# Queries' inverse norms in the exponential's scale, keys scaled alone

## The edit

Only the keys in `t1` are multiplied by their inverse norms. The queries go unscaled into the transposes and the scores. Since a query's inverse norm is one positive number for a row of scores, it is applied in the exponential, as its scale; the maximum of the unscaled scores (`smax`) is multiplied by the same number, and by -1, to give the bias (`nmax`). The sum of squares becomes two reductions, keys first, and the power becomes two operations of 8 columns, keys first, each with its own semaphore. The semaphore behind the sums still counts both reductions, and the clamp that follows covers all 16 sums. The exponential waits for the scaled maxima.

```diff
@@ -816,6 +816,7 @@
         qT = sb("qT", [P, HEADS // 2, P])
         kT = sb("kT", [P, B, HEADS // 2, 2, P])
         v = sb("v", [P, B, 2, INNER])
+        smax = sb("smax", [P, HEADS])
         nmax = sb("nmax", [P, HEADS])
         psm = sb("psm", [P, HEADS])
         rsm = sb("rsm", [P, HEADS])
...
@@ -1074,7 +1077,7 @@
                 project(b, 2, bank).then_inc(v_ps, 1)
 
             def qkT(l, t, b, bank):
-                pe.wait_ge(qk_final, done(l, t, b))
+                pe.wait_ge(k_final, done(l, t, b))
                 for n in range(HEADS):
                     mm = nc.tensor.transpose(psum[:, bank + n // 4, (n % 4) * P:(n % 4 + 1) * P], t1[:, b, n * P:(n + 1) * P], ident[:])
                 mm.then_inc(qkT_ps, 1)
...
@@ -1313,7 +1316,7 @@
                 nc.scalar.copy(qT[:].rearrange("p c n -> p (c n)"), psum[:, bank, :]).then_inc(qT_kept, 1)
 
             def exps(l, t, b, half):
-                act.wait_ge(max_found, 2 * done(l, t, b) - 1 + half)
+                act.wait_ge(max_scaled, 2 * done(l, t, b) - 1 + half)
                 before = done(l, t, b) - 1
                 if half == 0 and not (isinstance(before, int) and before == 0):
 
...
@@ -1321,7 +1324,7 @@
                 for n in range(4 * half, 4 * half + 4):
                     h = HEAD_AT[n]
                     one = probs[:, n].rearrange("p s j -> p (s j)")
-                    a = nc.scalar.activation(one, one, ACT.Exp, bias=nmax[:, n:n + 1], scale=-1.0, accum_out=psm[:, h:h + 1])
+                    a = nc.scalar.activation(one, one, ACT.Exp, bias=nmax[:, h:h + 1], scale=rn[:, b, h:h + 1], accum_out=psm[:, h:h + 1])
                 a.then_inc(exp_done, 1)
 
             def keep_pT(l, t, b):
...
@@ -1447,7 +1450,10 @@
 
             def sum_squares(l, t, b):
                 dve.wait_ge(squares, done(l, t, b))
-                nc.vector.tensor_reduce(ss[:, b], sq[:].rearrange("p (h d) -> p h d", d=DH), AX.X, ALU.add).then_inc(sumsq_raw, 1)
+                for j in (1, 0):
+                    a = nc.vector.tensor_reduce(ss[:, b, j * HEADS:(j + 1) * HEADS], sq[:, j * INNER:(j + 1) * INNER].rearrange("p (h d) -> p h d", d=DH),
+                                                AX.X, ALU.add)
+                a.then_inc(sumsq_raw, 1)
                 dve.wait_ge(sumsq_raw, done(l, t, b))
                 nc.vector.tensor_scalar(ss[:, b], ss[:, b], 1e-24, None, ALU.max).then_inc(sumsq, 1)
 
...
@@ -1455,12 +1461,12 @@
                 dve.wait_ge(rot_parts, done(l, t, b))
                 nc.vector.tensor_tensor(t1[:, b], t1[:, b], t2[:], ALU.add).then_inc(rot_sum, 1)
 
-            def scale_qk(l, t, b):
-                dve.wait_ge(rnorm, done(l, t, b))
+            def scale_k(l, t, b):
+                dve.wait_ge(rnorm_k, done(l, t, b))
                 dve.wait_ge(rot_sum, done(l, t, b))
-                v1 = t1[:, b].rearrange("p (h d) -> p h d", d=DH)
-                rb = rn[:, b].rearrange("p (h o) -> p h o", o=1).broadcast_to((P, 2 * HEADS, DH))
-                nc.vector.tensor_tensor(v1, v1, rb, ALU.mult).then_inc(qk_final, 1)
+                v1 = t1[:, b, INNER:2 * INNER].rearrange("p (h d) -> p h d", d=DH)
+                rb = rn[:, b, HEADS:2 * HEADS].rearrange("p (h o) -> p h o", o=1).broadcast_to((P, HEADS, DH))
+                nc.vector.tensor_tensor(v1, v1, rb, ALU.mult).then_inc(k_final, 1)
 
             def keep_kT(l, t, b, bank):
                 dve.wait_ge(qkT_ps, done(l, t, b))
...
@@ -1474,9 +1480,14 @@
                     dve.wait_ge(pT_ps, 2 * before)
                 dve.wait_ge(scores_ps, 2 * done(l, t, b) - 1 + half)
                 for n in range(4 * half, 4 * half + 4):
+                    h = HEAD_AT[n]
                     a = nc.vector.tensor_tensor_reduce(probs[:, n].rearrange("p s j -> p (s j)"), psum[:, n // 2, (n % 2) * 256:(n % 2 + 1) * 256],
-                                                       mask[:, kind, :], -1.0, -NEG, ALU.add, ALU.min, accum_out=nmax[:, n:n + 1])
+                                                       mask[:, kind, :], 1.0, NEG, ALU.add, ALU.max, accum_out=smax[:, h:h + 1])
                 a.then_inc(max_found, 1)
+                dve.wait_ge(max_found, 2 * done(l, t, b) - 1 + half)
+                dve.wait_ge(rnorm_q, done(l, t, b))
+                nc.vector.scalar_tensor_tensor(nmax[:, 4 * half:4 * half + 4], smax[:, 4 * half:4 * half + 4], -1.0, rn[:, b, 4 * half:4 * half + 4],
+                                               ALU.mult, ALU.mult).then_inc(max_scaled, 1)
 
             def keep_pT(l, t, b):
                 dve.wait_ge(pT_ps, 2 * done(l, t, b))
...
@@ -1644,7 +1655,8 @@
 
             def qk_norm(l, t, b):
                 pool.wait_ge(sumsq, done(l, t, b))
-                nc.gpsimd.tensor_tensor(rn[:, b], ss[:, b], mhalf[:], ALU.pow).then_inc(rnorm, 1)
+                nc.gpsimd.tensor_tensor(rn[:, b, HEADS:2 * HEADS], ss[:, b, HEADS:2 * HEADS], mhalf[:, 0:HEADS], ALU.pow).then_inc(rnorm_k, 1)
+                nc.gpsimd.tensor_tensor(rn[:, b, 0:HEADS], ss[:, b, 0:HEADS], mhalf[:, 0:HEADS], ALU.pow).then_inc(rnorm_q, 1)
 
             def row(l, t, b, first, edge):
                 if not first:
```

More of the change, by code:

```diff
@@ L862, in layers_block @@
         sumsq_raw = sem("sumsq_raw")
-        rnorm = sem("rnorm")
+        rnorm_k = sem("rnorm_k")
+        rnorm_q = sem("rnorm_q")
         rot_sum = sem("rot_sum")
-        qk_final = sem("qk_final")
+        k_final = sem("k_final")
         qkT_ps = sem("qkT_ps")
@@ L870, in layers_block @@
         max_found = sem("max_found")
+        max_scaled = sem("max_scaled")
         exp_done = sem("exp_done")
@@ L1553, in start @@
                 rotate_same(l, 0, 1, 6)
-                scale_qk(l, 0, 0)
+                scale_k(l, 0, 0)
                 keep_kT(l, 0, 0, 3)
@@ L1577, in step @@
                     gated(l, t - 1, 0)
-                scale_qk(l, t, 1)
+                scale_k(l, t, 1)
                 if g >= 1:
@@ L1606, in step @@
                     rotate_same(l, t + 1, 1, 6)
-                    scale_qk(l, t + 1, 0)
+                    scale_k(l, t + 1, 0)
                 normalise_o(l, t, 1, 5)
```

## What the kernel has to compute

```python
q = l2norm(q) * qs                 # t / clip(norm(t), 1e-12), per head
k = l2norm(k) * ksc
q, k = rotary_xpos(q, k)           # q*cos*scale + rotate_half(q)*sin*scale; k with 1/scale
...
bq = q.reshape(b, h, w, WINDOW, d) * QK_SCALE      # windows of 128
bk, bv = (look_around(bk), look_around(bv))        # own and preceding window: 256 keys
sim = jnp.einsum('bhwid,bhwjd->bhwij', bq, bk)
sim = jnp.where(mask, -jnp.finfo(sim.dtype).max, sim)
attn = jax.nn.softmax(sim, axis=-1)
out = jnp.einsum('bhwij,bhwjd->bhwid', attn, bv)
```

## The kernel as it stood

| | |
|---|---|
| time, median of 3 | 2027.36 us (2024.81 to 2027.77) |
| the profiled execution: time, span | 2025.67 us, 2023.8 us |
| TensorE matmul busy | 1794.9 us (89%) |
| VectorE busy | 1434.2 us (71%) |
| ScalarE busy | 828.6 us (41%) |
| GpSimd busy | 545.3 us (27%) |
| power of the sums, 128x16 (L1647) | 64 times, mean 3805 ns |
| exponential, 128x256 (L1324) | 512 times, mean 497 ns |
| mask and maximum, 128x256 (L1477) | 512 times, mean 420 ns |

### Profiler output for the unedited kernel

How to read it: one execution, slowest core, us unless ns; L and a number is a source line. 1 busy time by engine, 2 the same in 40 slices (tenths; PEclk the granted TensorE clock), 3 DMA queues, 4 the chain that set the end, 5 groups by cost and what they waited for, 6 DMA issues and landing times.

```text
span 2023.8 us, 36232 instructions
## 1 busy us (share of the span) xinstructions
PE 1794.9 (89%) x13890; PEld 1543.6 (76%) x13890; DVE 1434.2 (71%) x3432; ACT 828.6 (41%) x1994; POOL 545.3 (27%) x399
## 2 busy tenths in 40 slices
PE   4889889888589999999999998999999999999997
PEld 4677777777468888778788877788878887787886
DVE  3687877877567667777766677767777777777772
ACT  1111111112045455545545554454554555455542
POOL 0323432443122222222222222222223222222320
PEclk8788888887789999999999999999999999999998
DMA  6000000000210000000000001110000000000000
GB/s 188 19 7 12 12 11 6 12 11 11 60 35 4 4 5 3 4 4 5 4 4 5 4 3 48 45 48 15 20 14 14 21 14 14 14 21 14 14 15 29
DMA packets 44508, 40.13 MB, mean 20 GB/s; under 512 B 10092, under 2 KB 42880, under 8 KB 44336
## 3 DMA queue, kind: packets, MB, share of 16 engines
q1 hardware_dynamic: 43248, 36.76, 6.0%
q10 hardware_dynamic: 1088, 1.05, 0.2%
HBM read 25.22 MB, written 8.39 MB: 17 GB/s over the span
## 4 chain that ended last, share of the span: by engine, by line
PE 38%; DVE 15%; DMA 7%; POOL 7%; issue 6%; ACT 1%; POOLq 0%; DVEq 0%; SPq 0%
PE psum L1141 13%; PE psum L1063 7%; DMA hs<-x 7%; POOL rn L1647 6%; PE psum L1124 5%; PE psum L1089 4%; PE psum L1079 3%; PE psum L1117 3%; DVE t L1463 2%; DVE t L1430 2%; DVE ss L1450 2%; DVE t L1441 2%; DVE t L1442 1%; DVE x L1543 1%; DVE probsT L1483 1%
## 5 line engine op out<-in xcount | busy, mean ns | idle before, releaser
L1647 POOL TENSOR_TENSOR rn<-ss,mhalf 128x16 f32<-128x16 f32 x64 | 243.5, 3805 | 746.4 <-DVE ss L1452 746.4
L1324 ACT ACTIVATE probs<-probs,nmax 128x256 f32<-128x256 f32 x512 | 253.5, 497 | 161.5 <-DVE nmax L1477 161.5
L1141 PE MATMUL psum<-h2T,w 128*114 128x256 f32 (+1 forms) x2304 | 307.3, 288 | 1.4 <-DVE h2T L1530 1.4
L1063 PE MATMUL psum<-wqkv,hT 128*128 128x512 f32 x1152 | 301.1, 407 | 4.7 <-DVE hT L1421 4.7
L1141 PEld LDWEIGHTS psum<-h2T,w 128*114 128x114 f32 (+1 forms) x2304 | 281.7, 177 | 8.9 <-issue 5.3
L1063 PEld LDWEIGHTS psum<-wqkv,hT 128*128 128x128 f32 x1152 | 209.0, 190 | 56.8 <-issue 10.6
L1477 DVE CUSTOM_DVE_ANT_0 probs<-psum,mask 128x256 f32<-128x256 f32 x512 | 182.0, 420 | 37.5 <-PE psum L1089 37.1
L1536 DVE SCALAR_TENSOR_TENSOR hid<-psum,b,gate 114x256 f32<-114x256 f32 x192 | 92.8, 484 | 157.8 <-ACT gate L1351 157.7
L1351 ACT ACTIVATE gate<-psum,b 114x256 f32<-114x256 f32 x192 | 91.4, 476 | 219.0 <-PE psum L1141 213.0
L1151 PE MATMUL psum<-w,hid 114*128 114x256 f32 (+1 forms) x768 | 174.7, 383 | 1.7 <-DVE hid L1536 1.2
L1151 PEld LDWEIGHTS psum<-w,hid 114*128 114x128 f32 (+1 forms) x768 | 143.4, 190 | 31.0 <-issue 10.3
(11 more groups left out here) (143 smaller groups left out, 3189.2 us busy)
## 6 DMA issues: line engine op xcount, KB each, us to landing
raw<-in_wqkv SPq DMA_DIRECT2D x3, 1536.0 KB, 6.4
x<-in_x SPq DMA_DIRECT2D x32, 128.0 KB, 2.0
tab<-in_tables SPq DMA_DIRECT2D x2, 2048.0 KB, 11.1
x_scratch<-f_x SPq DMA_DIRECT2D x16, 256.0 KB, 2.1
x1t<-x_scratch SPq DMA_DIRECT2D x16, 256.0 KB, 4.1
out<-x SPq DMA_DIRECT2D x16, 256.0 KB, 4.0
hs<-x SPq DMA_DIRECT2D x64, 63.5 KB
raw<-in_w SPq DMA_DIRECT2D x2, 1364.0 KB, 9.0
```

Source lines behind the costliest of these rows:

```text
L1063: mm = nc.tensor.matmul(psum[:, bank, :], hT[:, b, a, c, 1 - c:1 - c + P], wqkv[:, m, c, j * INNER:(j + 1) * INNER], start=(n == 0), stop= ...
L1141: mm = nc.tensor.matmul(psum[0:n, UP_BANK[r], g * 256:(g + 1) * 256], w1[:, m, c, f0:f0 + n], h2T[:, a, c, :], start=(k == 0), stop=(k == 5))
L1324: a = nc.scalar.activation(one, one, ACT.Exp, bias=nmax[:, n:n + 1], scale=-1.0, accum_out=psm[:, h:h + 1])
L1647: nc.gpsimd.tensor_tensor(rn[:, b], ss[:, b], mhalf[:], ALU.pow).then_inc(rnorm, 1)
```

## Timing with the edit

The kernel now needs 1.7% less time.

The changed kernel takes 1990.61 us (median of 4 runs, 1983.44 to 1992.66), against 2026.16 us before in the same series. The ratio is 0.983, 95% interval 0.9804 to 0.9856: 36 us faster, a gain of 1.7% that is clear of the spread of the runs but smaller than 2%. The profiled execution took 1988.99 us, with a span of 1987.1 us.

The account below looks back on a forecast made before the run. The prediction took the kernel to be bound by TensorE, which works without a break except where a neighbour comes late. From 2027.4 us, less 48 for earlier transposes, plus 1 for leaks, it forecast about 1980 us, range 1970 to 1996.

Parts of the forecast that it names:

- The main term: Once a step, ahead of the next tile's batch 0 transposes: they start 1.5 us earlier, 32 x 1.5 = 48 us.
- The power of 8 columns: On GpSimd, the first power of each step: 2.1 us by a line through one column (0.55) and 16 (3.81).
- The keys' factors: Ahead of VectorE's scaling: they come at about 1215.8, before the rotation ends at 1216.45 as the last thing awaited.
- the strongest case against: GpSimd's power time mostly fixed, two of 3.8 us each, layer norm's power 1 us later: 2043 us; chance of slower 0.03.
- A scale read from a tile costs the exponential nothing: In ScalarE's exponentials: assumed that taking the scale from a tile adds no time, 0 us.
- all that leaks: Over the whole kernel: an allowance of 1 us in all for losses, added to the forecast time.
- The added operation on the maxima: On VectorE ahead of each half's exponentials: operation and wait cost 0.3 us, nearly all taken up by ScalarE's 0.27 idle.

## Review

### Why the prediction was right, and where it missed

The main cause of the 36 us gained is the earlier power for the keys. At the end of each of the 32 steps TensorE's transposes of the next tile's queries and keys waited for VectorE's scaling, and that for GpSimd's power; the wait was 53.8 us in all and fell to 6.4. With the power put back to one operation of 16 columns, and all else as changed, this wait was 46.0 us and the kernel took 2030.94 us instead of 1990.61. Scaling half the columns helped less, and reading the exponential's scale from a tile gave about 17 us back.

- **The main term, transposes 1.5 us earlier in each step and 48 us in all: right in its mechanism, a little small.** The wait fell by 47.4 us. With one part undone at a time, the layers (the stretch from the first power to the last, in one profiled execution each) became 40.7 us longer with the single power and 14.2 us longer with the scaling over all columns; together 54.9. With both in and the scale constant, the layers were 53.9 us shorter than before (1370.7 against 1424.6).
- **The power of 8 columns: estimated 2.1 us, measured 2.54 in the steps.** The line was drawn through 0.55 us for one column and 3.81 for 16, but the 3.81 held some 0.9 us that do not depend on the columns. At the start of the layers 16 columns took 2.90 us and 8 took 1.64, and a line through 0.55 and 2.90 gives 1.65; the last section shows what the 0.9 goes with.
- **The keys' factors 0.65 us before the end of VectorE's rotation (a product of batch 1's that stands ahead of the scaling in its program), which would then be the last thing awaited: just missed.** The power was 0.44 us longer than estimated, and it started 1.31 us ahead of that product instead of 1.63, most of it because the longer exponentials hold up TensorE and VectorE ahead of the sums (1.56 with a constant scale). So power and product both ended at 1198.54 us in the step shown, and the scaling started at 1198.57, 0.03 us behind the power, as before. The power stayed the last thing awaited, by about 0.1 us; TensorE's wait of 0.15 to 0.19 us in 28 steps (4.5 us in all) is what is left of it. That it cost no more was luck.
- **Two powers of 8 columns at 3.8 us each, the strongest case against: did not come about.** They took 4.2 us together, and the layer norm's power behind them still found GpSimd idle for 0.80 us.
- **"A scale read from a tile costs the exponential nothing": wrong, and the step that failed.** The exponential went from 497 to 589 ns. For batch 1 ScalarE had 0.27 us idle between the two halves of four; four exponentials of 92 ns more make 0.37, and the start came 0.19 later (1.69 us after the first masking began, before 1.50). So ScalarE's copy of the transposed x, which stands between the halves, comes 0.35 us late, the last four are longer as well, and TensorE waits 0.91 us instead of 0.17 for the second half. The wait for the inverted sums of the exponentials, which came right behind at 0.38 us a step, is covered in return. With a constant scale, the division of the queries by their norms left out, the kernel took 1969.47 us; in the layers alone that is 16.7 us less. The prediction had put 1 us for all that leaks.
- **The sum with the measured terms:** 54.9 us gained by power and scaling and 16.7 given back by the longer exponential make 38.2; the layers' stretch fell by 37.2 us. From the 2027.4 us before, the two terms give 1989, and 1990.61 was measured. The prediction of 1980 was some 16 us short in what is given back and some 7 short in what is gained. That the two misses partly offset each other is luck, and it helped the time to lie within 1970 to 1996.
- **The added operation on the maxima: the size was about right** (0.3 us estimated, 0.19 measured). The idle time takes it up when it is alone: with the constant scale the wait for the exponentials was 20.0 us in all, before the change 18.4. Together with the longer exponentials it was too much. Leaving it out of the changed kernel, with the scale still from the tile, brought 2.8 us in the layers of one profile and 8 us in the medians, too uncertain for a finer figure.

The Trainium skill, in "ScalarE: Activation LUTs", section "What ACT_TABLE_LOAD costs", puts about 93 ns on each operand of an activation that is read from a tile with one value per partition. This trace agrees with 92 ns for the scale.

### What to carry to other kernels

When a chain of small operations on several engines holds up the bottleneck, split the work by who needs it first: half the power, the half that the next engine waits for, was worth 41 us of the layers' time here, the halved product 14. But a factor folded into an operation of another engine need not be free: price the instruction with its new operand, 92 ns times 512, and look at how much slack that engine has where it feeds the bottleneck (0.27 us a step here). That ScalarE was busy only 41% of the span before didn't help, since its idle time lay elsewhere.

### What the runs showed of the hardware

The scale from a tile added 92 ns to an exponential of 128x256, whose bias already came from one; in medians, it took 587 ns with the scale from the norms, the same when the bias came from another tile (zeros), and 496 with the scale constant again.

The power took 1.64 us for 8 columns and 2.90 for 16 at the start of the layers, and 2.54 and 3.82 in the steps: 0.9 more both times. In the steps it starts 0.16 to 0.18 us after VectorE's sum of two tiles began (1195.82, 1.22 us long, in the step shown), and at the start of the layers it starts before that sum, as in the changed kernel's timeline:

```profile
537.52 1.64 POOL L1658 TENSOR_TENSOR rn<-ss,mhalf 128x8 f32<-128x8 f32 x1 [9.09 <-DVE ss L1458]
537.68 1.22 DVE L1462 TENSOR_TENSOR t<-t 128x1024 f32<-128x1024 f32 x1
```

The extra 0.9 us is close to what was left of the sum when the power began (1.04 us). The other way round nothing shows: the sum took its usual 1.22 us although the power had begun 0.16 us before it, and in the steps the keys' scaling took its usual 0.69 us (1198.57) although the second power had begun 0.07 us before it (1198.50). Another GpSimd operation, an addition of two tiles of 512 columns, was followed by a longer VectorE operation: in the kernel before, 14 scalings of batch 1 that began 0.14 to 0.16 us behind it took 2.19 to 2.22 us instead of 1.22, for example:

```profile
1385.43 1.27 POOL L1671 TENSOR_TENSOR x<-x,x1t 128x512 f32<-128x512 f32 x1
1385.59 2.19 DVE L1463 TENSOR_TENSOR t<-t,rn 128x1024 f32<-128x1024 f32 x1
```

The Trainium skill, in "SBUF — State Buffer", section "SBUF: two separate sides", says that a GpSimd operation that reads SBUF and a VectorE operation with two inputs in SBUF shut each other out for the whole instruction, and that the one that starts first goes first. The power behind the sum and the scaling behind the addition agree with it; the sum and the scaling behind a power do not, at 1.22 and 0.69 us. No run was made to find out what sets the power apart from the addition.
